# An mLSTM cross-attention and FFN kernel: FFN lag of three slots, value step and head chain ahead of C, FFN weights made by ScalarE and GpSimd

**Trace summary.** How to read it: one execution, slowest core, us unless ns; L and a number is a source line. 1 busy time by engine, 2 the same in 40 slices (tenths; PEclk the granted TensorE clock), 3 DMA queues, 4 the chain that set the end, 5 groups by cost and what they waited for, 6 DMA issues and landing times.

```text
span 127.5 us, 3302 instructions
## 1 busy us (share of the span) xinstructions
PE 108.8 (85%) x1087; PEld 76.0 (60%) x1087; DVE 103.5 (81%) x347; ACT 78.1 (61%) x226; POOL 62.0 (49%) x137
## 2 busy tenths in 40 slices
PE   4999797849898646999979999999999989898960
PEld 4888693332264224267746867657757667696940
DVE  5469958999669999866699899999999999847431
ACT  4012859970959967296959897889797362525110
POOL 6835030446484877818181845864841644520000
PEclk9999999975569995599999999999999999999997
DMA  3896125865951349700220894100100100110101
GB/s 74 216 233 164 31 58 206 252 138 193 303 170 31 54 175 302 202 8 0 41 47 21 279 284 144 44 0 5 41 0 0 44 2 0 49 44 0 41 5 41
DMA packets 13537, 12.56 MB, mean 99 GB/s; under 512 B 2112, under 2 KB 11728, under 8 KB 13520
## 3 DMA queue, kind: packets, MB, share of 16 engines
q1 hardware_dynamic: 12384, 12.00, 33.4%
q10 hardware_dynamic: 1136, 0.35, 1.1%
HBM read 9.99 MB, written 1.31 MB: 89 GB/s over the span
## 4 chain that ended last, share of the span: by engine, by line
POOL 35%; issue 27%; PE 15%; DVE 9%; DMA 5%; ACT 4%; ACTq 2%; POOLq 1%; DVEq 0%
POOL maxb L941 9%; POOL rs_x L910 7%; POOL rs_h L910 6%; PE pF L438 5%; DMA s_in<-in_L_ffn_s 5%; POOL x2p L960 5%; PE pS L368 3%; POOL ve_x L909 3%; POOL ve_h L909 2%; PE pF L417 2%; POOL vals L931 2%; PE pF L354 2%; DVE cmat L696 1%; DVE h L790 1%; ACT dmat L550 1%
## 5 line engine op out<-in xcount | busy, mean ns | idle before, releaser
L550 ACT ACTIVATE dmat<-maxb,aT 128x128 f32<-128x128 f32 x128 | 39.2, 391 | 0.4 <-DVE maxb L685 0.4
L438 PE MATMUL pF<-h,w 128*128 128x256 f16 x256 | 30.3, 273 | 0.0
L438 PEld LDWEIGHTS pF<-h,w 128*128 128x128 f16 x256 | 24.7, 98 | 2.6
L790 DVE SCALAR_TENSOR_TENSOR h<-pF,h 128x512 f16<-128x512 f32 x32 | 20.9, 680 | 5.9 <-ACT h L573 5.9
L573 ACT ACTIVATE h<-pF 128x512 f16<-128x512 f32 x32 | 18.1, 591 | 9.8 <-PE pF L438 9.8
L368 PE MATMUL pS<-q_heads,qcT 64*128 64x512 f32 x64 | 22.0, 734 | 1.7 <-DVE cmat L696 1.7
L696 DVE SCALAR_TENSOR_TENSOR cmat<-pS,dmat 128x512 f32<-128x512 f32 x32 | 20.5, 683 | 0.8 <-PE pS L368 0.7
L960 POOL TENSOR_TENSOR x2p<-x,x2p 128x128 f16<-128x128 f32 x16 | 6.8, 428 | 26.7 <-ACT x2p L565 26.7
L941 POOL TENSOR_SCALAR_AFFINE_SELECT maxb<-maxb 128x1024 f32<-128x1024 f32 x14 | 15.4, 1098 | 6.0 <-DMA maxb<-running_max 6.0
L380 PEld LDWEIGHTS pO<-cmat,vals 128*32 128x32 f32 x256 | 6.7, 118 | 11.6 <-issue 9.6
L380 PE MATMUL pO<-cmat,vals 128*32 128x128 f32 x256 | 11.6, 305 | 1.7 <-POOL vals L931 1.7
(11 more groups left out here) (93 smaller groups left out, 171.8 us busy)
## 6 DMA issues: line engine op xcount, KB each, us to landing
maxb<-running_max SPq DMA_DIRECT2D x14, 512.0 KB, 5.5
xs<-in_x SPq DMA_DIRECT2D x4, 256.0 KB, 5.6
q_heads<-qcT SPq DMA_DIRECT2D x32, 32.0 KB, 2.2
out<-outb SPq DMA_DIRECT2D x8, 128.0 KB, 1.8
cs_in<-in_ctx SPq DMA_DIRECT2D x3, 256.0 KB, 6.9
cs_in<-in_ctx ACTq DMA_DIRECT2D x1, 256.0 KB, 4.2
k_in<-in_L_ffn_k SPq DMA_DIRECT2D x1, 256.0 KB, 6.2
running_max<-max_row SPq DMA_DIRECT2D x4, 64.0 KB, 1.8
```

The lines of the kernel that those rows point to most:

```text
L438: last = pe.matmul(bank[:, u], w1[:, k, columns], h1[:, k, part], start=(k == 0 and part == 0), stop=(k == FT - 1 and part == 1))
L550: last = act.activation(dmat[:, n % 2, h], maxb[:, g % 2, j, h], ACT.Exp, bias=aT[:, g % 2, j, h:h + 1], scale=-1.0)
L790: dve.scalar_tensor_tensor(out=hidden(f, m, 1), in0=ffn_place(f, m), scalar=0.0, in1=hidden(f, m, 0), op0=ALU.max, op1=ALU.subtract).then_ ...
```

**Old kernel.**

- time, median of 2 runs: 128.74 us (128.69 to 128.79)
- the profiled execution, its own time: 129.33 us
- its span: 127.5 us
- mean granted TensorE clock: 0.927
- DMA moved: 12.56 MB

**Reference program.**

```python
q = layernorm(x)                                   # k = v = ctx
ig, fg = (concat[q,k,v] @ w.T + b).T               # per head
cs = cumsum(log_sigmoid(fg)); log_D = tril(cs_i - cs_j) + ig_j
m = max_j(log_D);  D = exp(log_D - m)
C = (q_h @ k_h.T) / sqrt(16) * D
h = (C / (max(|C.sum|, exp(-m)) + 1e-6)) @ v_h
x = x + layernorm(h) * ln_scale
y = layernorm(x)
y = s0 * concat[y,-y] @ (+-1 from k0);  y = 2*relu(y)     # 256 -> 512
y = s1 * y @ (+-1 from k1);             y = 2*relu(y)     # 512 -> 512
out = x + s2 * y @ (+-1 from k2)                          # 512 -> 128
```

**Change tried.**

- `FFN_LAG` goes from 5 to 3.
- VectorE's slot: the head chain of batch n-1 stands together ahead of `make_c(n)`, and `residual`, `x_statistics` and `x_moments` of batch n-1 behind it, `norm_x(n-1)` at the slot's end. Before, these steps of different batches were interleaved. The layernorm of q for the last group is made in slots 0 to 6 in batches.
- TensorE's slot: `weigh(n-1)` and `turn_x2(n-2)` come first, `turn_o(n-1)` ahead of `scores(n)`, and the early FFN sum is cut in two halves around them; four `keep_busy` products in slots 1 and 2.
- x2 is transposed once in float32 (pX), and split into its halves behind the transpose, the high one by ScalarE, the low one by VectorE. Before, ScalarE and GpSimd split it ahead of two float16 transposes.
- ScalarE's slot begins with `take_o`; the exponentials are in three pieces around the early `high`.
- The FFN scalars move from VectorE to GpSimd, the conversions of w0 and w2 from VectorE to ScalarE and GpSimd; w1 is made ahead of `gate_logs(0)`. GpSimd takes the values of four batches in one operation.
- The broadcast maxima of batches 0 and 1 lie in pF and pO, and each half is signalled by itself.

```diff
-FFN_LAG = 5
+FFN_LAG = 3
...
-        x2p = sb("x2p", [128, 2, 2, D], F16)
...
-        pX = ps("pX", [128, 2, 2, TOK], F16)
+        pX = ps("pX", [128, 2, TOK])
...
-            if i == 1:
-                return pS[:, 4 * half:4 * half + 4]
-            return pF[half][:, :].rearrange("p a (h s) -> p (a h) s", s=S)
+            if i == 1 and half == 1:
+                return pO[:, :]
+            return pF[2 * i + half][:, :].rearrange("p a (h s) -> p (a h) s", s=S)
...
+                pe.wait_ge(x2_ready, n + 1)
+                pe.transpose(pX[:, f % 2, S * j:S * (j + 1)], x2[:, n % 2], ident[:, :]).then_inc(x2_turned, 1)
+
...
             spread_max(1)
+            scores(0)
             turn(1, 1)
             turn(1, 0)
-            scores(0)
             gates(1)
             for n in range(SLOTS):
                 g, k = divmod(n, GB)
                 prepare = n < B and g + 1 < NG
                 early, late = ffn_of_slot(n)
+                if 0 <= n - 1 < B:
+                    weigh(n - 1)
+                if 0 <= n - 2 < B:
+                    turn_x2(n - 2)
                 if prepare and k == 0 and n > 0:
                     gates(g + 1)
-                if 0 < n < B:
-                    scores(n)
                 if prepare and (k == 1 and g > 0 or n == 2):
                     turn_am(g + 1)
                 if k == 3 and g + 2 < NG:
                     turn(g + 2, 1)
+                for f, m in early:
+                    if m == LAST:
+                        ffn(f, m)
+                    else:
+                        ffn(f, m, range(FU // 2))
+                if 0 < n < FFN_LAG:
+                    keep_busy(4)
                 if 0 <= n - 1 < B:
-                    weigh(n - 1)
-                if 0 <= n - 4 < B:
-                    turn_x2(n - 4)
+                    turn_o(n - 1)
+                if 0 < n < B:
+                    scores(n)
                 if k == 3 and g + 2 < NG:
                     turn(g + 2, 0)
                 for f, m in early:
-                    ffn(f, m)
-                if 0 <= n - 1 < B:
-                    turn_o(n - 1)
+                    if m < LAST:
+                        ffn(f, m, range(FU // 2, FU))
                 for f, m in late:
                     ffn(f, m)
 
...
+            def ffn_weights_0_2():
+                for part in range(2):
+                    act.activation(w0_part[:, part], k0_in[:, part], ACT.Copy, scale=s_work[:, 4:5]).then_inc(w0_parts, 1)
+                act.activation(w2[:, :, :], k2_in[:, :, :], ACT.Copy, bias=-1.0, scale=2.0).then_inc(w2_ready, 1)
...
-            def x2_take_high(n):
-                act.wait_ge(x2_ready, n + 1)
-                if n >= 2:
-                    act.wait_ge(x2_turned, n - 1)
-                act.copy(x2p[:, n % 2, 0], x2[:, n % 2]).then_inc(x2_high, 1)
+            def x2T_take_high(f):
+                act.wait_ge(x2_turned, FG * (f + 1))
+                if f >= 2:
+                    act.wait_ge(ffn_sums, sums_to(f - 2, LAST // 2 - 1))
+                act.copy(x2T[:, f % 2, 0], pX[:, f % 2]).then_inc(x2T_high, 1)
...
+            ffn_weights_1()
             gate_logs(0)
-            ffn_weights_1()
+            ffn_weights_0_2()
             gate_out(0)
-            decay(0, range(NH // 2))
+            decay(0, range(NH))
             turn_out(1, 1)
-            decay(0, range(NH // 2, NH))
             turn_out(1, 0)
             for n in range(SLOTS):
                 g, k = divmod(n, GB)
                 prepare = n < B and g + 1 < NG
                 for f, m in ffn_of_slot(n - 1)[1]:
                     high(f, m)
+                if 0 <= n - 1 < B:
+                    take_o(n - 1)
+                if (n - FFN_LAG) % FG == 0 and 0 <= n - FFN_LAG < B:
+                    x2T_take_high((n - FFN_LAG) // FG)
                 if prepare and k == 0 and n > 0:
                     gate_logs(g + 1)
-                if prepare and k == 1 and g > 0:
+                if prepare and k == 1 and g > 0 or n == 2:
                     gate_out(g + 1)
-                if n == 1:
-                    take_o(0)
                 if k == 3 and g + 2 < NG:
                     turn_out(g + 2, 1)
-                if 1 <= n - 1 < B:
-                    take_o(n - 1)
+                decay(n + 1, range(NH // 2))
                 if k == 3 and g + 2 < NG:
                     turn_out(g + 2, 0)
-                if n == 2:
-                    gate_out(1)
-                decay(n + 1, range(NH))
+                decay(n + 1, range(NH // 2, 3 * NH // 4))
                 for f, m in ffn_of_slot(n)[0]:
                     high(f, m)
-                if 0 <= n - 3 < B:
-                    x2_take_high(n - 3)
+                decay(n + 1, range(3 * NH // 4, NH))
                 if n == 0:
                     gate_logs(1)
 
...
             def take_x2T(f):
-                dve.wait_ge(x2_turned, FG * (f + 1))
-                if f >= 2:
-                    dve.wait_ge(ffn_sums, sums_to(f - 2, LAST // 2 - 1))
-                dve.tensor_copy(x2T[:, f % 2], pX[:, f % 2]).then_inc(x2T_ready, 1)
+                dve.wait_ge(x2T_high, f + 1)
+                dve.tensor_tensor(x2T[:, f % 2, 1], pX[:, f % 2], x2T[:, f % 2, 0], ALU.subtract).then_inc(x2T_ready, 1)
...
-            ffn_scalars()
             forget_min(0)
             norm_group(1)
             gate_scans(0)
             q_group(2)
             direct_mask(0)
             direct_mask(1)
-            ffn_weights_0_2()
             for n in range(SLOTS):
                 g, k = divmod(n, GB)
                 prepare = n < B and g + 1 < NG
-                before = ffn_of_slot(n - 1)[1]
                 early, late = ffn_of_slot(n)
                 behind = 0 <= n - 1 < B
-                for f, m in before:
+                for f, m in ffn_of_slot(n - 1)[1]:
                     low(f, m)
+                if (n - FFN_LAG) % FG == 0 and 0 <= n - FFN_LAG < B:
+                    take_x2T((n - FFN_LAG) // FG)
                 if prepare and k == 0 and n > 0:
                     forget_min(g + 1)
+                if behind:
+                    at = normalizer_1(n - 1)
+                    at = normalizer_2(n - 1, at)
+                    at = normalizer_3(n - 1, at)
+                    head_out(n - 1, at)
+                    h_moments(n - 1, h_statistics(n - 1))
+                    h_centred(n - 1)
                 if n < B:
                     make_c(n)
                 if n == 0:
...
                     gate_scans(1)
                 if prepare and k == 0 and n > 0:
                     gate_scans(g + 1)
-                if (n - FFN_LAG) % FG == 0 and 0 <= n - FFN_LAG < B:
-                    take_x2T((n - FFN_LAG) // FG)
-                q_at = q_statistics(n + 3 * GB)
                 if behind:
-                    at = normalizer_1(n - 1)
-                if n >= 1:
-                    norm_q(n + 3 * GB - 1)
-                if behind:
-                    at = normalizer_2(n - 1, at)
-                residual(n - 2)
-                if behind:
-                    at = normalizer_3(n - 1, at)
-                norm_x(n - 3)
-                if behind:
-                    head_out(n - 1, at)
-                if 0 <= n - 2 < B:
-                    x_at = x_statistics(n - 2)
-                if behind:
-                    at = h_statistics(n - 1)
-                q_moments(n + 3 * GB, q_at)
-                if 0 <= n - 2 < B:
-                    x_moments(n - 2, x_at)
-                if behind:
-                    h_moments(n - 1, at)
+                    residual(n - 1)
+                    x_moments(n - 1, x_statistics(n - 1))
+                if n < GB:
+                    q_moments(n + 3 * GB, q_statistics(n + 3 * GB))
                 for f, m in early:
                     low(f, m)
-                if behind:
-                    h_centred(n - 1)
+                if n in (GB + 1, GB + 2):
+                    norm_q(2 * n + 2)
+                    norm_q(2 * n + 3)
+                norm_x(n - 1)
 
         @block.gpsimd
         def _(pool):
...
-            def take_values(n):
-                if n >= B:
-                    return
-                g, j = divmod(n, GB)
-                if j == 0:
-                    pool.wait_ge(ctx_loaded[g], 16)
-                if n >= 2 * GB:
-                    pool.wait_ge(pv_ready, n - 2 * GB + 1)
-                pool.tensor_copy(vals[:, g % 2, j, :, 0:DH], cs_in[:, n].rearrange("p (h d) -> p h d", d=DH)).then_inc(vals_ready, 1)
+            def take_values(g):
+                pool.wait_ge(ctx_loaded[g], 16)
+                if g >= 2:
+                    pool.wait_ge(pv_ready, GB * (g - 1))
+                pool.tensor_copy(vals[:, g % 2, :, :, 0:DH].rearrange("p j h d -> p (j h) d"),
+                                 cs_in[:, GB * g:GB * (g + 1)].rearrange("p j (h d) -> p (j h) d", d=DH)).then_inc(vals_ready, 1)
...
+            def ffn_weights_0():
```

(81 more changed lines are left out.)

**Outcome.** The edit cost 33.8% of the run time.

The changed kernel took 1.338 times the time of the kernel before (95% interval 1.330 to 1.345): about 172.6 us against a median of 129.0 us. Its median over all runs is 175.1 us (171.7 to 178.6); the ratio is taken over the undisturbed runs of both.

The account below looks back on a forecast made before the run. The prediction took VectorE's order as the bound of the slot. From 128.7 us it added 9 for the loop and took off 2.5 for the ramp and 5 for the tail: 130.2 us, range 122.5 to 135.5.

Parts of the forecast that it names:

- The order on VectorE loses the filling between dependent operations: VectorE's slot in the loop: seven links lose 0.11 us of filling each, about 0.8 us per slot, 12 us over fifteen slots.
- The loop's idle time on VectorE is 8 us: Main loop: VectorE idles 8 us; the new order, with FFN work from slot 3, may fill 6.5 of it.
- 12 + 3.5 = 15.5: VectorE's work in the loop: 12 us from lost filling, plus about 3.5 us for one FFN more inside the loop.
- The tail keeps 5 us: Tail: loses one FFN's TensorE work, 1.03 + 1.07 + 3.66 us, of which 5 us should be kept as gain.
- The ramp gains 2.5 us: Ramp: VectorE loses nine scalar steps and three weight conversions, at 0.20 us or more each, about 2.5 us.
- The way to the other side: Early slots bound by TensorE's clock and waits; FFN work holds the clock full: 123 us; faster by over 2% given 0.34.

**Why the prediction was wrong.**

The prediction said 130.2 us, within 122.5 to 135.5; the changed kernel took 1.338 times the time before (1.330 to 1.345), about 172.6 us. The main cause is that the change brings every step of a batch so near to the next that they form rings through the in-order queues of the engines, and the slot cannot be shorter than such a ring. One goes from C over the value product, its transpose and the head chain to the next C. The other goes within the same slot from residual and statistics over `norm_x` and the transpose of x2 to the transpose behind it in TensorE's queue, for which the next head chain waits. The slot went from 5.24 to 8.16 us, which over fifteen slots is 43.9 us, the whole loss. With the distances between the batches, the interleaving and the place of C put back, and nearly everything else of the change kept, the kernel took 1.013 times the time before (1.005 to 1.021).

Point by point:

- *The order on VectorE loses the filling between dependent operations, 0.8 us a slot, 12 us in all.* Right. In the kernel before, with only VectorE's order changed so that the head chain and then the residual chain are contiguous, the slot grew by 0.82 us, 12.2 us over the loop. Its trace shows 8.2 us of overlap between operations lost and 2.9 us of small gaps gained, 11.1 us or 0.74 us a slot; longer waits for other engines (2.7 us) and shorter durations (1.6 us) bring it to 12.2. That kernel took 1.136 times the time before (17.5 us); the other 5.4 us came behind the last C. The Trainium skill, VectorE: DVE Perf Modes, The DRAIN you can't avoid, says that the next operation does not start until the pipe is empty, but a next one that is not held starts earlier. The trace agrees with the second half: an independent neighbour started 0.08 us before the end, a dependent one 0.03 to 0.04 us behind it.
- *The loop's idle time on VectorE is 8 us, and the new order may fill 6.5 of it.* This is the step that failed, and it failed in sign. The 8 us were read well: from the first C to the last VectorE was idle 7.7 us. But instead of falling by 6.5 this rose by 20.9, to 28.6 us, and VectorE's busy time there rose by 22.9 us where the prediction added 12 + 3.5 = 15.5; together that is a loop longer by 43.9 us where the prediction had 9. The prediction took VectorE's occupancy for the bound and did not ask, for each wait at the head of a queue, what that wait holds up behind it. It called the new order one that "waits for the transposed values only once", but did not follow that wait back: `turn_o` stood behind `turn_x2` in TensorE's queue, `turn_x2` waited for `norm_x` at the very end of VectorE's slot, and the head chain at the beginning of the next slot waited for `turn_o`. With `turn_x2` alone moved behind `turn_o`, the kernel fell from 1.338 to 1.227 times the time before, and the head chain's wait from 10.3 to 1.4 us. The second wait, C behind the head chain, was worth another 9 us: with lag and interleaving back the kernel took 140.8 us (1.085 times the time before), and with C first again 132.6 (1.013 times).
- *The sum has no term for operations that grow longer.* This was missed. `norm_x`, between 0.29 and 0.34 us before, took 0.82 to 1.12 us in eleven of its sixteen executions, since it now starts together with GpSimd's mask, and it ends with it. This is a large part of the 15.9 us more of VectorE's busy time (13.6 - 4.8 = 8.8 us), but only a small one of the loss: with the mask moved away the kernel took 1.311 times the time before instead of 1.338, about 3.4 us less, and 3.1 us of busy time turned up on the residual, over which the mask then lay.
- *The tail keeps 5 us.* The term of the sum that was too large: from the last C to the end it takes 24.9 us instead of 27.0, a gain of 2.1 us. Not even that is the lag's for certain, because C now stands later in its slot: with the lag at five again and C still behind the head chain this stretch took 24.6 us, and with C first again 27.1.
- *The ramp gains 2.5 us.* It gained nothing; the first C starts at 22.59 us instead of 21.96. The scalar steps did leave VectorE, but they still stand ahead of the first C: w1 is now made ahead of the gates' logarithms on ScalarE, waits there for these steps and takes 2.09 us, so the first logarithm chain starts at 14.60 us instead of 12.39.
- *The way to the other side, steady FFN work holds the clock at full and the loop hardly grows.* It did not come: the mean granted clock is 0.887 where it was 0.927, with TensorE busy 69% of the span. The clock is not the cause of the loss either: from the first C to the last it is 0.87 where it was 0.89. In the run with one transpose moved it was 0.95, and TensorE's busy time in the loop was 4.0 us less, so up to that much of its 14 us may be the clock's.

What is not settled is how much of the residual chain's share belongs to the shorter lag by itself and how much to its want of filling: both were put back in one run. The 5.4 us behind the last C in the kernel with only VectorE's order changed are not explained either.

**What to carry to other kernels.**

Before moving a step forward in one engine's queue, walk from it over all queues until you come back to it: the length of that ring, waits and all, is the shortest slot, whatever the busy shares say. Work of older batches between dependent steps is not disorder to be tidied; here it hid 0.1 us a link, and it keeps the ring slack. What a shorter lag saves here, it saves in the tail, once (2.1 us, C's later place in its slot included), and what it takes from the slack is paid in every slot (together with the new order 2.9 us, fifteen times).

**What the runs showed of the hardware.**

- Two kinds of VectorE operation with all their tensors in SBUF ended only when the GpSimd operation that ran at the same time had ended: `norm_x`, 128x128 float32, took 1.10 us beside a mask of 1.10 us that had started 0.07 us earlier, and 0.35 us without one; a residual (two SBUF tensors) that started 0.48 us into the mask took 0.76 us instead of 0.34. The Trainium skill, GPSIMD Engine Reference, Key points, says that GpSimd shares its SBUF interfaces with VectorE and contends with instructions in a 2-port mode or with two SBUF inputs. The trace agrees for the residual, which has two SBUF inputs. `norm_x` reads one SBUF tensor, and no run here shows whether it ran in a 2-port mode. The VectorE operation ended 0.07 us (`norm_x`) and 0.14 us (residual) behind the GpSimd operation.
- A chain of small dependent operations on VectorE costs more than the same operations interleaved with independent ones: from the first C to the last the same 239 operations kept VectorE busy 70.9 us interleaved and 77.5 us with the dependent ones in a row, although their durations added up to 85.7 and 84.1 us. An independent operation started 0.08 us before the end of its forerunner, a dependent one 0.03 to 0.04 us behind it. The seven from the first normalizer to the centred head took 1.78 us up to C in the changed kernel.
